# Expert blocks interleaved with the last routing steps, by an early and a late block table

### What is the reference?

```
x = x + self_attention(layernorm(x))        # 16 heads of 8, rotary, window of 32 keys
x = x + cross_attention(layernorm(x), ctx)  # window of 16 keys, causal
h = layernorm(x)
probs = softmax(h @ gate_w)                 # 8 experts
topw, topi = top_k(probs, 2); topw /= sum(topw)
x = x + sum over the 2 chosen experts e of topw * (gelu(h @ w1[e]) @ w2[e])   # 128 -> 512 -> 128
```

### Which lines change?

The change makes two block tables. `EARLY = 30` full blocks are known from the counts of the first 22 tiles alone: 22 tiles give 5632 rows to 8 experts, at most 127 of each expert don't fill a block. Their table is worked out on DVE in steps 25 to 30 of cross-attention. The other 41 blocks follow by a second table from the final counts. SP reads the rows of the first six blocks; ACT those from block 6 on, as before. At iteration 24 ACT waits for the late table, all sends and all pads. SP writes all eight pads.

The last five steps are handed out piece by piece (`go` runs a given number of pieces of a step) between the iterations of the experts, in an order written out for each engine. The Gelu table is loaded ahead of them; the last two Exp of the routing become a subtraction and a power on POOL (`ratio_pool`). In the last steps DVE makes the statistics ahead of the routing. The second layer's outputs lie in the banks `p_qk` and `p_probsT`; the 18 matmuls on constants are gone. The order on ACT is that of PE for the first nine iterations.

```diff
-            send_pads(sp, range(E // 2))
+            sp.wait_ge(s_tab, 1)
+            for t in range(4):
+                sp.wait_ge(s_sent[t], 16 * TOPK * len(range(t, EARLY_TILES, 4)))
+            for i in range(LEAD):
+                first = sp.value_load(table_at(1, i), min_val=0, max_val=E * CAP)
+                sp.dma_start(got[:, i, :], sent[bass.ds(first, P), :]).then_inc(s_got[i], 16)
+            send_pads(sp, range(E))
...
@@ -427,6 +453,9 @@
                     tokens = xnT[:, (c + 3) % 2, :]
                     nc.tensor.matmul(p_qk[:, 0:P], wq, tokens, start=True, stop=True)
                     nc.tensor.matmul(p_qk[:, P:2 * P], wk, tokens, start=True, stop=True).then_inc(s_qkraw, 1)
+                if not own and isinstance(h, int) and c == B - 2:
+                    nc.tensor.wait_ge(s_qk, 2 * B)
+                    table_pe(0)
...
+                if not own and isinstance(h, int) and c > B - 2:
+                    normalise(h, c)
+                    yield
+                    add_result(h, c)
+                    statistics(h, c)
+                    yield
+                    route_dve_bank(h, c)
+                    route_dve(h, c)
+                    yield
...
+        def ratio_pool(c):
+
+            _, pair = choosing(0, c)
+            nc.gpsimd.wait_ge(s_choose, CHOOSE_STEPS * pair + 3)
+            nc.gpsimd.tensor_tensor(gap[:, :], top[:, :, 1:2].squeeze(2), top[:, :, 0:1].squeeze(2), ALU.subtract).then_inc(s_gap, 1)
+            nc.gpsimd.wait_ge(s_gap, (c - B) // 2 + 1)
+            nc.gpsimd.wait_ge(s_place, PLACE_STEPS * pair - PLACE_STEPS + 4)
+            plain(nc.gpsimd)
+            nc.gpsimd.tensor_tensor(ratio[:, :, :].squeeze(2), euler[:, 0:1].to_broadcast([P, 2]), gap[:, :], ALU.pow).then_inc(s_ratio, 1)
...
+        def blocks_of(first_rows, spare):
+            step_of_table(V.tensor_tensor(nblocks[:, :], begin[:, :], first_rows, ALU.subtract))
+            step_of_table(V.tensor_scalar(count_i[:, :], nblocks[:, :], float(spare), None, ALU.add))
+            step_of_table(V.tensor_scalar(nblocks_i[:, :], count_i[:, :], 7, None, ALU.arith_shift_right))
+
+        def ends_of_blocks():
+
+            V = nc.vector
+            step_of_table(V.tensor_copy(nblocks[:, :], nblocks_i[:, :]))
+            step_of_table(V.tensor_tensor(summands[:, :, :], cv(C_UPTO, E * E).rearrange("p (e b) -> p e b", b=E),
+                                          nblocks[:, :].unsqueeze(1).to_broadcast([P, E, E]), ALU.mult))
+            step_of_table(V.tensor_reduce(ends[:, :], summands[:, :, :], AX.X, ALU.add))
+
+        def passed_blocks():
+
+            V = nc.vector
+            step_of_table(V.tensor_tensor(past[:, 0, :], number.to_broadcast([P, E]), ends[:, :], ALU.is_ge))
+            step_of_table(V.tensor_tensor(past[:, 1, :], past[:, 0, :], skip[:, :], ALU.mult))
+            step_of_table(V.tensor_reduce(block_sum[:, :], past[:, :, :], AX.X, ALU.add))
+
+        def table_to_row(late, at, n):
+
+            V = nc.vector
+            V.wait_ge(s_blockT, late + 1)
+            V.tensor_copy(block_tab[0:1, :, at:at + n], p_blocks[late][0:1, :].rearrange("p (w b) -> p w b", w=2)[:, :, 0:n]).then_inc(s_tab, 1)
+            V.wait_ge(s_tab, late + 1)
...
+        def early_table(c):
+
+            V = nc.vector
+            if c == EARLY_TILES + 3:
+                V.wait_ge(s_begun, EARLY_TILES // 2)
+                blocks_of(cv(C_REGION, E), 0)
+            if c == EARLY_TILES + 4:
+                ends_of_blocks()
+            if c == EARLY_TILES + 5:
+                step_of_table(V.tensor_scalar(skip[:, :], nblocks[:, :], -float(P), float(CAP), ALU.mult, ALU.add))
+                passed_blocks()
+            if c == EARLY_TILES + 6:
+                step_of_table(V.tensor_scalar(block_f[:, 0:1], block_sum[:, 0:1], float(E - 1), float(F), ALU.min, ALU.mult))
+                V.scalar_tensor_tensor(out=block_f[:, 1:2], in0=number, scalar=float(P), in1=block_sum[:, 1:2], op0=ALU.mult, op1=ALU.add).then_inc(s_block, 1)
+            if c == B - 2:
+                table_to_row(0, 0, EARLY)
...
+        def left_by_early():
+
+            V = nc.vector
+            step_of_table(V.tensor_scalar(early_ends[:, 1:E + 1], ends[:, :], float(EARLY), None, ALU.min))
+            step_of_table(V.tensor_tensor(early_blocks[:, :], early_ends[:, 1:E + 1], early_ends[:, 0:E], ALU.subtract))
+            step_of_table(V.scalar_tensor_tensor(out=late_start[:, 0:E], in0=early_blocks[:, :], scalar=float(P), in1=cv(C_REGION, E), op0=ALU.mult, op1=ALU.add))
+            step_of_table(V.tensor_tensor(late_room[:, :], late_start[:, 1:E + 1], late_start[:, 0:E], ALU.subtract))
+            step_of_table(V.scalar_tensor_tensor(out=late_row[:, :], in0=number, scalar=float(P), in1=late_start[:, 0:1], op0=ALU.mult, op1=ALU.add))
...
+        def late_blocks():
+
+            V = nc.vector
             V.wait_ge(s_begun, B // 2)
+            V.tensor_copy(region_end[:, :], begin[:, :]).then_inc(s_pads, 1)
+            blocks_of(late_start[:, 0:E], P - 1)
+            ends_of_blocks()
+
+        def late_table():
+
+            V = nc.vector
+            step_of_table(V.scalar_tensor_tensor(out=skip[:, :], in0=nblocks[:, :], scalar=-float(P), in1=late_room[:, :], op0=ALU.mult, op1=ALU.add))
+            passed_blocks()
+            step_of_table(V.tensor_scalar(block_f[:, 0:1], block_sum[:, 0:1], float(E - 1), float(F), ALU.min, ALU.mult))
+            V.tensor_scalar(block_f[:, 1:2], block_sum[:, 1:2], late_row[:, 0:1], float(E * CAP), ALU.add, ALU.min).then_inc(s_block, 1)
...
+            if isinstance(h, int) and c + LEAD == EARLY:
+                nc.scalar.wait_ge(s_tab, 2)
+                for t in range(4):
+                    nc.scalar.wait_ge(s_sent[t], 16 * TOPK * B // 4)
+                nc.scalar.wait_ge(s_padsent, 16 * (E + 1))
+            if c >= 0 and block_there(h, c, LEAD):
                 read_rows(h, c, LEAD)
...
-            pe.wait_ge(s_slot, B // 2)
-            table_pe()
-            for _ in range(18):
-                nc.tensor.matmul(p_qk[:, :], ident_bf[:, :], before_bf[:, :].unsqueeze(1).to_broadcast([P, 4, P]), start=True, stop=True)
-            expert_steps(pe, expert_pe)
+            steps = {c: kinds[1][0](0, c) for c in range(B - 1, B + 4)}
+            pe.wait_ge(s_probs, 4 * B)
+            for c in (-2, -1, 0):
+                expert_pe(0, c, None)
+            go(steps[B - 1], ALL)
+            expert_pe(0, 1, None)
+            go(steps[B], 3)
+            expert_pe(0, 2, None)
+            go(steps[B], ALL)
+            expert_pe(0, 3, None)
+            expert_pe(0, 4, None)
+            go(steps[B + 1], ALL)
+            expert_pe(0, 5, None)
+            expert_pe(0, 6, None)
+            go(steps[B + 2], ALL)
+            expert_pe(0, 7, None)
+            expert_pe(0, 8, None)
+            go(steps[B + 3], ALL)
+            for c in (9, 10, 11):
+                expert_pe(0, c, None)
+            table_pe(1)
+            expert_steps(pe, expert_pe, 12)
...
+            steps = {c: kinds[1][2](0, c) for c in range(B - 1, B + 4)}
+            go(steps[B - 1], ALL)
+            expert_pool(0, 1, None)
+            expert_pool(0, 2, None)
+            go(steps[B], ALL)
+            ratio_pool(B)
+            expert_pool(0, 3, None)
+            expert_pool(0, 4, None)
+            go(steps[B + 1], ALL)
+            for c in (5, 6, 7):
+                expert_pool(0, c, None)
+            ratio_pool(B + 2)
+            expert_pool(0, 8, None)
+            expert_pool(0, 9, None)
+            go(steps[B + 3], ALL)
+            expert_steps(pool, expert_pool, 10)
...
+            cols = {}
             dve.wait_ge(s_moe_w, 16 * B)
-            dve.wait_ge(s_tab, 1)
-            expert_steps(dve, expert_dve)
+            expert_dve(0, -2, cols)
+            expert_dve(0, -1, cols)
+            go(steps[B - 1], 2)
+            expert_dve(0, 0, cols)
+            go(steps[B - 1], ALL)
+            expert_dve(0, 1, cols)
+            go(steps[B], 2)
+            expert_dve(0, 2, cols)
+            go(steps[B], ALL)
+            go(steps[B + 1], 2)
+            expert_dve(0, 3, cols)
+            expert_dve(0, 4, cols)
+            go(steps[B + 1], ALL)
+            expert_dve(0, 5, cols)
+            left_by_early()
+            expert_dve(0, 6, cols)
+            go(steps[B + 2], ALL)
+            expert_dve(0, 7, cols)
+            expert_dve(0, 8, cols)
+            go(steps[B + 3], ALL)
+            expert_dve(0, 9, cols)
+            late_blocks()
+            expert_dve(0, 10, cols)
+            late_table()
+            expert_dve(0, 11, cols)
+            table_to_row(1, EARLY, BLOCKS - EARLY)
+            expert_steps(dve, expert_dve, 12)
```

More of the change, by code:

```diff
@@ L33 @@
 U = 8
+EARLY, EARLY_TILES = 30, 22
+assert EARLY <= (EARLY_TILES * P * TOPK - E * (P - 1)) // P and EARLY_TILES % 2 == 0
 C_IDENT = 0
@@ L44 @@
 C_REGION = C_ROWNO + 1
-C_END = C_REGION + E
+C_UPTO = C_REGION + E
```

(7 more changed lines are left out.)

188 lines of the change are left out of this document (94 added, 94 removed).

### Where does the old version spend its time?

How to read it: one execution, slowest core, us unless ns; L and a number is a source line. 1 busy time by engine, 2 the same in 40 slices (tenths; PEclk the granted TensorE clock), 3 DMA queues, 4 the chain that set the end, 5 groups by cost and what they waited for, 6 DMA issues and landing times.

```text
span 562.7 us, 30637 instructions
## 1 busy us (share of the span) xinstructions
PE 485.7 (86%) x11903; PEld 400.6 (71%) x11903; DVE 372.7 (66%) x1314; ACT 332.5 (59%) x985; POOL 308.3 (55%) x413
## 2 busy tenths in 40 slices
PE   2689999999999798898999999973799999999930
PEld 2367777777776566676777777751599999999920
DVE  5467888888877355677877777665166666666626
ACT  3367778777786576787888887852134343343400
POOL 2444455445536343577778786767055555555624
PEclk9999999999999898999999999985799999999985
DMA  8211111111110000011111111012222222222139
GB/s 234 77 57 50 47 57 56 48 50 51 56 58 23 13 17 13 23 48 31 38 33 38 33 41 37 28 36 85 48 68 72 67 64 71 65 67 72 48 138 322
DMA packets 40801, 34.93 MB, mean 62 GB/s; under 512 B 6413, under 2 KB 37263, under 8 KB 40736
## 3 DMA queue, kind: packets, MB, share of 16 engines
q1 hardware_dynamic: 24752, 19.62, 11.1%
q0 software_dynamic: 4320, 8.53, 4.6%
q10 hardware_dynamic: 11664, 5.88, 4.4%
HBM read 18.58 MB, written 11.68 MB: 54 GB/s over the span
## 4 chain that ended last, share of the span: by engine, by line
PE 79%; issue 6%; DVE 4%; DMA 3%; SPq 2%; POOL 2%; ACT 1%; ACTq 1%; DVEq 0%; POOLq 0%
PE p_scores L1029 11%; PE p_probsT L533 11%; PE p_att_bank L523 8%; PE p_scores L416 8%; PE p_att_bank L1038 6%; PE p_v_bank L1038 5%; PE p_scores L461 4%; PE p_v_bank L486 4%; PE p_scores L409 4%; PE p_att_bank L471 3%; PE p_qk L437 2%; PE p_qk L428 2%; PE p_v_bank L502 2%; PE p_att_bank L820 2%; SPq L330 2%
## 5 line engine op out<-in xcount | busy, mean ns | idle before, releaser
L662 POOL TENSOR_TENSOR k_heads<-qk,consts 128x512 f32<-128x512 f32 x64 | 66.8, 1044 | 99.8 <-DVE qk L724 58.2
L1114 POOL DMA_INDIRECT expert_results<-weighted,result_at x71 | 75.5, 1063 | 71.5 <-DVE weighted L1102 49.1
L737 DVE TENSOR_REDUCE shift<-p_scores 128x8 bf16<-128x512 f32 (+1 forms) x128 | 74.1, 619 | 24.0 <-PE p_scores L416 23.5
L1078 ACT ACTIVATE hidden<-p_scores 128x512 f32<-128x512 f32 x71 | 42.4, 597 | 78.9 <-PE p_scores L1029 58.7
L560 ACT COPY probsT<-p_probsT 128x512 f32<-128x512 f32 x128 | 75.6, 590 | 21.1 <-PE p_probsT L533 21.0
L533 PE MATMUL p_probsT<-consts,probs 128*128 128x128 f32 x512 | 80.0, 280 | 0.4
L566 ACT ACTIVATE probs<-p_scores 128x512 f32<-128x512 f32 x128 | 78.0, 610 | 0.3 <-PE p_scores L461 0.3
L1029 PE MATMUL p_scores<-gotT,w_now 128*128 128x128 f32 x568 | 76.7, 279 | 1.6 <-ACT gotT L1081 1.6
L878 POOL DMA_INDIRECT sent_rows<-row,slot_u x64 | 64.3, 1005 | 15.8 <-issue 15.8
L1029 PEld LDWEIGHTS p_scores<-gotT,w_now 128*128 128x128 f32 x568 | 70.5, 195 | 1.8 <-ACT gotT L1081 1.8
L619 ACT COPY values<-p_v_bank 32x128 f32<-32x128 f32 x256 | 68.4, 267 | 2.2
(11 more groups left out here) (133 smaller groups left out, 951.6 us busy)
## 6 DMA issues: line engine op xcount, KB each, us to landing
got<-sent_rows ACTq DMA_DIRECT2D x71, 66.0 KB, 1.9
swapped<-raw SPq DMA_DIRECT2D x64, 64.0 KB, 1.9
w<-w_in SPq DMA_DIRECT2D x32, 128.0 KB, 2.3
back<-expert_results SPq DMA_DIRECT2D x8, 512.0 KB, 6.6
ctxT<-ctxT_in SPq DMA_DIRECT2D x32, 64.0 KB, 1.9
out<-x SPq DMA_DIRECT2D x8, 256.0 KB, 5.2
x<-x_in SPq DMA_DIRECT2D x4, 448.0 KB, 9.8
expert_results<-weighted,result_at POOLq DMA_INDIRECT x71, 2.4
```

What stands on the lines that cost most here:

```text
L662: nc.gpsimd.tensor_tensor(k_heads[:, :, BLK:], qk[:, 1:2, :].to_broadcast([P, G, P]), cv(C_HEAD, G).unsqueeze(2).to_broadcast([P, G, P]), ...
L737: nc.vector.tensor_reduce(shift[:, half * 8:half * 8 + 8], p_scores[:, half * 8:half * 8 + 8, low:WIN], AX.X, ALU.max).then_inc(s_max, 1)
L1114: nc.gpsimd.indirect_dma_start(out=results, out_offset=bass.IndirectOffsetOnAxis(ap=result_at[:, slot:slot + 1], axis=0), in_=weighted[:, ...
```

### How long did it take before?

| what | us |
|---|---|
| median of 3 runs | 566.7 |
| the runs | 567.04, 566.70, 563.69 |
| span of the profiled execution | 562.7 |
| PE busy in it | 485.7 (86%) |
| DVE busy | 372.7 (66%) |
| ACT busy | 332.5 (59%) |
| POOL busy | 308.3 (55%) |

### What happened to the run time?

Faster: a run takes 1.5% less time than it did.

The changed kernel took 555.25 us, the median of 4 runs (551.89 to 559.67); the kernel before took 565.58 beside it, also 4 runs (563.69 to 567.04). The ratio is 0.9849, interval 0.981 to 0.9888: 1.5% faster. The profiled execution of the changed kernel took 551.89 us. It is the shortest of the four, 3.4 us under their median, so its dates are on the good side.

The account below looks back on a forecast made before the run. PE bounds both sides of a hole; after the change POOL's queue sets iteration 12, at 414.6 including 0.7 for the early table, against 425.8. So 566.7 - 11.2 = 555.5 us, range 548 to 565.

Parts of the forecast that it names:

- First rows and first layer of block 0: Start of the expert pipeline: first rows land at 374.4, step 31 starts at 378.1 in place of 372.2, losing 6 us.
- Step 31: Routing step 31: 6.0 us in place of 4.76 to the attention output, ends 4.8 and 7, output ready at 384.1.
- POOL is the queue that decides, not PE.: Mixture from 384.1: POOL's 15 DMAs, ratios and waits sum to 23.1 us, last ratio at 407.2; PE ends at 406.7.
- From the last ratio to iteration 12: Sequential DVE chain of placing, copies and table operations to 413.5, then PE turns the table: iteration 12 at 413.9.
- DVE's value loads from the table, which I count as hidden: DVE's stream: loads cost nothing; if they stand in its stream, the prediction fails towards C.
- The early table: Cross-attention steps 25 to 30: 13 dependent DVE operations cost 0.7 us, ends 0 and 2.6; PE's products covered.
- The tail: From iteration 12 to the end of the span: 136.9 us, left as they are by the change.
- rival F: Iteration 24 waits for the late sends; needs 16 us more than counted; chance within the 0.20 of C.
- Rival B: POOL isn't behind and PE alone sets the date: 18.4 us gained, 548.3; chance 0.08.
- Rival C: Hand-offs between engines cost 8.0 us more in sum: gain 3.2, 563.5; chance 0.20.
- Rival D: PE's clock stays at 1.2 GHz in the mixture: 18.8 us lost against 11.2 gained, 574.3; chance 0.06.
- Rival E: Port lock: each of POOL's 15 DMAs waits for a DVE copy of 0.43, 6.5 us; gain 4.7, 562.0; chance 0.05.

Follow-up runs that it names:

- the repeat: The changed kernel unedited, measured once more beside the later runs: 557.43 us, ratio 0.9851 to the kernel before.
- e1: Changed kernel with POOL making the ratio of the last pair ahead of the results of blocks 4 to 6: 552.9 us, ratio 0.977 to the kernel before.
- e2: Changed kernel with one more result (block 7) ahead of the last pair's ratio on POOL: 559.2 us, ratio 0.987 to the kernel before.
- e3: Changed kernel with the late table spread over iterations 13 to 17 and turned by PE after iteration 17: 557.7 us, ratio 0.984 to the kernel before.
- e7: Changed kernel with the last two pairs' ratios by Exp on ACT in place of POOL: 557.7 us, ratio 0.985 to the kernel before.
- e12: Changed kernel with DVE loading each weight offset from the table one iteration earlier, up to iteration 10: 554.6 us, ratio 0.983 to the kernel before.
- e9: Kernel before plus the twelve early table operations on DVE in steps 25 to 28, result unused: 567.1 us, ratio 1.0031 to the kernel before.
- e16: Changed kernel with e14's edits, e3's spread table and twelve constant matmuls while PE waits for the first rows: 549.98 us, ratio 0.9732 to the kernel before.
- e10: Changed kernel, steps 31 to 35 whole before the experts, last ratio ahead of tile 28 and 29 sends, two weight copies before step 31: 559.3 us, ratio 0.989.
- e4: Changed kernel, steps 31 to 35 whole before the experts, last ratio behind tile 28 and 29 sends, first weight copies behind last step: 566.2 us, ratio 0.999.
- e14: Changed kernel with e1's and e12's edits, and ACT's row reads behind its Gelu and copy: 554.4 us, ratio 0.980 to the kernel before.

### Why was the prediction right?

Predicted were 555.5 us with a range of 548 to 565; measured 555.25. The gain was forecast as 11.2 us from 566.7; measured beside each other it is 10.3 us (565.58 to 555.25), and 7.7 with the repeat. The sum gave a span of 551.5; the profiled execution had 550.0, with iteration 12 at 413.4 where the sum said 414.6. The mechanism was right: POOL's queue, the last ratio, DVE, PE, in this order. That the date came within 1.2 us is in part luck. Two terms were off in opposite directions, and a third piece is no property of the change: its profile was 1.6 us ahead of that of the kernel before at tile 24, where both do the same work, so that the output of tile 30 came at 371.56 in place of the 372.6 of the sum (371.88 and 0.7). Counted from that output, the sum put iteration 12 at 42.0 us, and measured were 41.8 and, in the repeat, 42.8.

- **First rows and first layer of block 0.** Forecast: landing 374.4, step 31 from 378.1. The first rows were turned at 373.5, and step 31 began at 376.7, 1.4 us early: the address was there sooner than the 371.5 I put for it (the copy of the table began at 370.38). From the output of tile 30 it is 1.0 us less than forecast, 5.2 in place of 6.2.
- **Step 31.** I took 6.0 us to the ready output, with ends 4.8 and 7. It took 4.9 (376.73 to 381.64), 0.2 more than the 4.7 of the kernel before by the same ends. With the line above, the output came 2.5 us before its date. The low clock I had charged for fell mostly on the first layer here; in the profiles of e1, e2, e3, e7 and the repeat, the same up to there, the step took 5.4 to 5.8 us, so this profile was on the short side, and a part of the miss is luck.
- **"POOL is the queue that decides, not PE."** Shown: 23.1 us forecast for its queue, 23.4 measured by the same ends (381.64 to 405.05), with exactly the 15 DMAs counted; the date moves by 1.26 for one DMA in e2 and by 4.0 for three in e1.
- **From the last ratio to iteration 12.** Forecast 6.7 us, measured 8.3. The step that failed is the one I named as the weak one: "DVE's value loads from the table, which I count as hidden". Two of them weren't, 0.94 and 0.77 us; e12 removes 1.66. This term was 1.6 us too cheap.
- **The early table.** 0.7 forecast, of bounds 0 to 2.6. The steps from tile 24 to 30 show 0.6 for the operations (e9) and 0.7 to 1.3 in all. I had counted PE's part as covered, and the step from tile 29 to 30, in which the table is turned and copied, is 0.55 us longer.
- **The tail.** 136.9 forecast, 136.6 measured; the late reads and sends never showed in it, so rival F did not occur.
- **Rival B** (PE alone, 548.3) did not occur in the change, since PE had its pause of 2 us and its waits; e16 comes near to it, with iteration 12 18.5 us earlier than before (35.4 against 53.9), the 18.4 us that B gave. **Rival C** occurred in part: the value loads are 1.7 us of hand-offs, and PE's waits for ACT are 3.2. **Rival D** fell: the clock was 1.00 from 380 to 405. A piece of it is real, one that I had not priced: the layers at the low clock behind the new pause, two in the change and three in its repeat. **Rival E**: a result send beside weight copies took 0.97 to 1.14 us in the mixture, and the DMAs started 1.26 to 1.44 us apart. The Trainium skill ("SBUF — State Buffer", section "SBUF: two separate sides") says that GpSimd can't write its DMA descriptors while DVE runs such a copy, by which each send could have waited for a whole one. The rows show 0.01 to 0.18 us over the 0.96 of a send alone, so the rival fell.

The forecast was thus right for the date of iteration 12. What I had not seen is where the gain comes from: I argued as if working on blocks between the routing steps brought it, and e10 shows that the order in sequence, with the early table and the rest of the change, brings most of it.

### What carries over to other kernels?

When a chain of lookups gates a phase, first find out what the first few pieces of that phase need, and give them only that: here the early table with well-chosen orders, and no interleaving, gave most of the gain (e10), while the same table with badly placed waits gave none (e4). The interleaving added little until its own pauses were mended together. In an interleaved stretch count the DMAs in front of each small result that another engine waits for; that queue, at about 1.27 us each, set the date to within 0.3 us of the sum. And cost a register load from a table as a wait, not as nothing, unless it is issued well ahead of its use.

### What did the runs show of the hardware that I had not expected?

A load of a register from the table by DVE, issued directly before its use, held the engine for 0.94 and 0.77 us; issued one iteration earlier it cost nothing that shows. A pause of 2.0 to 3.2 us on PE, in a stretch that had been at the full clock, was followed by one (e12) to four (e2) layers at 1.6 to 2.1 us each in place of 0.9, and by two and three in two executions of the same kernel (152.1 against 154.5 us of stretch). It isn't so each time: behind a wait of 1.78 (e1) and one of 2.32 us (e14) the layers stayed at the full clock.
